# Dense tiles of a graph network's tail spread anew over its relation steps

**Profiler page.** One profiled execution on the slowest core, in us unless ns is written; L12 is line 12 of the kernel. 1 busy time (PEld: TensorE's weight loads), 2 busy tenths in 40 slices (PEclk: granted clock), 3 DMA queues, 4 the chain that ended last, 5 costly groups with the idle time before them and its releaser, 6 DMA issues. The chain is left out here.

```text
span 2771.8 us, 56699 instructions
## 1 busy us (share of the span) xinstructions
PE 2425.6 (88%) x14347; PEld 1809.1 (65%) x14347; DVE 1798.7 (65%) x6151; ACT 1374.8 (50%) x5453; POOL 1718.1 (62%) x1824
## 2 busy tenths in 40 slices
PE   2798999897999999899969999977777899999995
PEld 0786878784555555444438888865555677777775
DVE  2556655754555555333348888868888788888885
ACT  0111111113555555444424444437888777777773
POOL 0777767753444444477747777747777477777534
PEclk9999999998999999999989999989999999999995
DMA  4776857676888888677867787756666666766652
GB/s 149 188 208 164 219 153 216 183 197 188 266 267 268 267 266 267 186 216 219 234 198 213 226 233 230 227 168 169 174 177 171 164 191 190 194 180 187 183 151 60
DMA packets 544538, 554.89 MB, mean 200 GB/s; under 512 B 173850, under 2 KB 388089, under 8 KB 543379
## 3 DMA queue, kind: packets, MB, share of 16 engines
q1 hardware_dynamic: 345969, 340.35, 40.4%
q10 hardware_dynamic: 143520, 150.69, 17.9%
q0 software_dynamic: 54848, 61.56, 10.5%
HBM read 338.40 MB, written 215.16 MB: 200 GB/s over the span
## 5 line engine op out<-in xcount | busy, mean ns | idle before, releaser
L1358 POOL DMA_INDIRECT layer_Z<-agg,layer_idx x196 | 186.3, 951 | 270.2 <-DMA layer_Z<-x_src 221.5
L876 ACT ACTIVATE sums_xT<-sums_pRel,b_pair 128x256 f32<-128x256 f32 x196 | 92.6, 473 | 471.6 <-PE sums_pRel L940 461.5
L2401 POOL DMA_INDIRECT out<-tail_M,out_idx x196 | 198.0, 1010 | 134.5 <-issue 128.7
L1487 DVE BATCH_NORM_STATS2 statD<-layer_pH 128x512 f32 (+1 forms) x196 | 136.7, 697 | 218.4 <-PE layer_pH L1383 218.4
L2377 POOL DMA_INDIRECT tail_A<-agg,tail_ue x228 | 218.1, 957 | 91.3 <-issue 75.5
L1794 PEld LDWEIGHTS tail_pU<-U_h,tail_dh 128*128 128x128 f32 x1568 | 240.5, 194 | 21.7
L859 POOL DMA_INDIRECT sums_Z<-in_x,sums_dst_i x196 | 200.6, 1023 | 79.5 <-issue 62.2
L2389 POOL DMA_INDIRECT tail_M<-msg_by_rel,rel_pos x196 | 190.6, 972 | 87.1 <-issue 57.6
L1794 PE MATMUL tail_pU<-U_h,tail_dh 128*128 128x128 f32 x1568 | 241.5, 277 | 0.0
L1779 PE MATMUL tail_dH<-tail_dh,tail_Wr1s 128*128 128x512 f32 x392 | 213.5, 628 | 31.8 <-DVE tail_dh L1870 29.5
L1790 PE MATMUL tail_pU<-U_x,tail_xT 128*128 128x256 f32 (+1 forms) x784 | 238.3, 386 | 1.3 <-DVE tail_dh L1870 1.2
(11 more groups left out here) (367 smaller groups left out, 6553.1 us busy)
## 6 DMA issues: line engine op xcount, KB each, us to landing
h_dense<-layer_h0d SPq DMA_DIRECT2D x195, 256.0 KB, 3.7
tail_dh<-h_dense ACTq DMA_DIRECT2D x187, 256.0 KB
layer_run_dst_tile<-dst_flat SPq DMA_DIRECT2D x98, 256.0 KB
h_dst<-bn_h SPq DMA_DIRECT2D x98, 256.0 KB
sums_xd<-in_x SPq DMA_DIRECT2D x195, 128.0 KB
xT_dense<-sums_xT ACTq DMA_DIRECT2D x195, 128.0 KB
layer_xT<-xT_dense SPq DMA_DIRECT2D x195, 128.0 KB
out<-tail_o SPq DMA_DIRECT2D x195, 128.0 KB
```

Of the source, the lines that this page charges most:

```text
L1358: eng.indirect_dma_start(Z[:, slot, j, IN:P], None, agg0, bass.IndirectOffsetOnAxis(ap=idx[:, slot, j:j + 1], axis=0))\
L2401: eng.indirect_dma_start(out, bass.IndirectOffsetOnAxis(ap=out_idx[:, t:t + 1], axis=0), M[:, t, :], None, bounds_check=N_NODES - 1, oob_i ...
```

**Old kernel.**

| | before |
|---|---|
| median of the timed runs | 2772.16 us |
| the profiled execution: time / span | 2773.47 us / 2771.8 us |
| PE busy | 2425.6 us, 88% |
| PE weight loads | 1809.1 us, 65% |
| DVE busy | 1798.7 us, 65% |
| ACT busy | 1374.8 us, 50% |
| POOL busy | 1718.1 us, 62% |
| ACT busy from 2040 to 2080 us (relation steps) | 32.80 of 40 us |
| POOL busy from 2040 to 2080 us | 29.47 of 40 us |
| PE busy from 2400 to 2440 us (sum steps) | 37.98 of 40 us |
| ACT busy from 2400 to 2440 us | 29.20 of 40 us |

**Reference program.**

```python
def sage_conv(x, src, dst, Wl, Wr, b):
    n = x.shape[0]
    agg = jax.ops.segment_sum(x[src], dst, num_segments=n)
    deg = jax.ops.segment_sum(jnp.ones((src.shape[0],), x.dtype), dst, num_segments=n)
    agg = agg / jnp.clip(deg, 1.0)[:, None]
    return agg @ Wl.T + x @ Wr.T + b
...
h = jax.nn.relu(batchnorm(sage_conv(x, src, dst, Wl0, Wr0, b0), g0, be0)); res = h
h = jax.nn.relu(batchnorm(sage_conv(h, src, dst, Wl1, Wr1, b1), g1, be1)) + res
x = _layernorm(x + sage_conv(h, src, dst, Wl2, Wr2, b2))
# second layer: one weight for each relation, mean over incoming edges
msg_r = (x[src] @ rel_weight[r]) * (edge_type == r)[:, None]     # summed over r into dst
out = segment_sum(msg, dst) / max(in_degree, 1) + x @ self_weight + bias
return _layernorm(x + out)
```

**Patch.** Before, steps 0 to 59 have one dense tile each and later ones three each. After it, steps 0 to 53 have one, one and two tiles in turn (72 tiles), steps 54 to 59 have none, and steps from 60 on have three each. With `FIRST_SUM` = 62, `EARLY` is 60; with `R_GROUPS` = 57, `DRAIN` is 54.

```diff
             EARLY = FIRST_SUM - 2
 
+            DRAIN = R_GROUPS - 3
+
             def first_tile(G):
-                return G if G < EARLY else EARLY + 3 * (G - EARLY)
+                return min(G, DRAIN) * 4 // 3 + 3 * max(0, G - EARLY)
 
             def tiles(G, ahead):
 
```

**After the run.** Slower: a run takes 0.92% more time than it did.

The changed kernel takes 2799.62 us (median of four runs, 2796.3 to 2803.49) against 2773.7 us for the kernel before, timed beside it. The ratio is 1.0092, 95% interval 1.0075 to 1.011: slower by 26 us. The range that was forecast ended at 2799.

The account below looks back on a forecast made before the run. The prediction took ScalarE to bound the relation steps. Added tiles +51.8 us, emptied steps -14 and shorter sum steps -22.7 gave +15 us, that is 2787 us, with a range of 2775 to 2799.

Parts of the forecast that it names:

- In the relation steps ScalarE has no slack: Relation steps: ScalarE was taken as the limiting engine, with squares of one dense tile every 5.17 us and no usable gap.
- 18 x 2.88 = 51.8 us: Relation steps 0 to 53: 18 added dense tiles, each 2.88 us of ScalarE time, were to cost 51.8 us more.
- 14 us less: Steps 54 to 59 without tiles: 11 us to the last gather's landing plus 9 for the chain, 20 instead of 34.
- 5.67 us each, 22.7 us less: Sum steps: dense work ends four steps sooner, each saving 5.67 us of GpSimd's idle time before scatters, 22.7 us less.
- The way to the other side: Relation-step gaps absorb a fifth per added tile (39 us), light steps save 18, sum steps 27: 2766 us; faster, chance 0.11.

**Why the prediction was right in direction and wrong in size.**

**The main cause.** The loss is in relation steps 0 to 53. They took 61.9 us more for 18 added dense tiles, 3.44 us a tile, because every step is one relay of handovers through VectorE, TensorE and ScalarE, and a second tile adds 3.27 us to a lap of 5.16. Laid end to end, the rows of a lap with one tile are TensorE's transposes and first product (1.3 us), VectorE's operations on the tile and its aggregate (2.7), ScalarE's root (0.3) and VectorE's norm factors and copy of the messages (0.9), which releases TensorE again: 5.2 us, and 8.4 with two tiles. The sum steps gave back only 25.0 us and the emptied steps 3.9, with 3.7 just behind them (in the profiled pair: +0.7 + 61.9 - 3.9 - 3.7 - 25.0 = +30.0 us; in the medians +25.9). With the 18 tiles added and the six steps left full, the kernel was as slow (2803.5 us, ratio 1.0096); with only the six steps emptied it was slower by 0.14%.

Against the forecast of +15 us the profiled pair shows +30.0: the tiles cost 10.1 us more than forecast and steps 54 to 59 gave back 10.1 less, the sum steps gave back 2.3 more and the stretch just behind the emptied steps 3.7, which was not in the sum. The sign was right partly by luck: any limit in the relation steps that the added tiles pass through gives a loss, and the one that was named was not it.

**"In the relation steps ScalarE has no slack": wrong, the first step that failed.** It was read from ScalarE's squares of a dense tile, which come every 5.17 us, and from the gap before them that its own load issues fill. With one activation of 0.49 us taken from every dense tile of the changed kernel (one run), ScalarE was busy 174.5 instead of 191.4 us of 240, and the median step of two tiles stayed at 8.43 us, that of one at 5.16. That ScalarE ended its work just when VectorE's moments came was a tie, not a limit, as the timeline of the kernel before shows: ScalarE's normalisation and VectorE's last operation on the moments end at the same time, 2145.3 us.

```profile
2143.89 1.42 ACT L2459 ACTIVATE tail_x<-tail_A,tail_std 128x64 f32<-128x64 f32 x4
2145.11 0.21 DVE L2508 TENSOR_SCALAR tail_mv<-tail_mv 128x4 f32<-128x4 f32 x1
2145.35 0.21 ACT L2454 ACTIVATE tail_std<-tail_mv 128x4 f32<-128x4 f32 x1
```

By contrast a mere reordering moved the time: both tiles ahead of the relation work made the step of two tiles 9.29 us, where 9.4 was forecast from the handovers, and the kernel 1.018 of before. In the kernel without that activation, VectorE's copy of the messages put ahead of its two norm factors shortened the 54 steps by 12.7 us (one run of each). ScalarE is a part of the relay all the same: in a step of two tiles its load issues take 0.9 us of the lap and its squares and root of the second tile 2.3 of 8.4. What was taken away from it, the shift, lies beside these links.

The Trainium skill, page "Perfetto Trace Analysis", section "Identifying the Most-Contended Engine", says to find the engine with the highest occupancy and to optimize this one first. Here ScalarE had it in the relation steps, 0.84 of the time before and 0.80 in the changed kernel, where VectorE had 0.75, and cutting ScalarE's work there moved no step: the measurement decides, and it goes by the handovers.

**"18 x 2.88 = 51.8 us": mis-sized, 61.9.** The trace of the changed kernel holds one step of 10.12 us; with the relation loads put ahead of the dense stores these steps took 57.7 us more than before, with the six steps left full 58.9. The price of a tile was taken from a stretch of dense tiles alone. Behind relation work the second tile costs 3.27 us in its own step. With it comes a knock-on: TensorE idles 2.20 us behind such a step, where it idles 1.54 behind a plain one, and 10 of the 16 steps that follow (steps 6 to 53) took 5.85 us or more instead of 5.03. Before, 4 of the 47 steps 6 to 52 did. In all of these steps the granted clock of the first 2.2 us was 0.50 to 0.80, and in the step of 10.12 us too; over the 240 us from 1900 it fell from 0.97 to 0.94. Of its two levels, 2.4 and 1.2 GHz, TensorE was thus more often at the lower one. The Trainium skill, page "TensorE: Matmul & The Clock Gate", Part 1, says that the gate follows how busy TensorE has been; this trace agrees, with the lower level behind 10 of 16 idle times of about 2.20 us and, before, behind 4 of 47 of at most 1.72.

**"Without tiles" steps 54 to 59 take 20 us, "14 us less": wrong, 27.1 us, 3.9 less.** (The forecast counted from ScalarE's squares in step 54, 34 us before; the measured figures count from VectorE's sum of group 54, 31.0 us before. From the sum of group 53 it was 38.9 us before and 35.6 changed.) The forecast let the last relation gather start in step 53. It needs its rows of edges first, and SyncE issued that load behind the stores of both dense tiles: GpSimd waited 9.5 us for it. With the load issued ahead of the stores the stretch fell from 27.1 to 22.7 us, but the stretch behind it grew by 2.6 and the kernel as a whole took 2798.8 us, no clear gain over 2799.6. The chain behind the last sum (norm, transpose, product, store) took 12.7 us in the changed kernel, 11 to 13 in every kernel with these steps emptied, and not 9.

**"5.67 us each, 22.7 us less" in the sum steps: right, 25.0 us.** Full sum steps have a median of 11.9 us and those without dense tiles 6.0, in both kernels; four of them changed kind.

**The way to the other side** had the relation steps absorb a part of the added tiles, so that these cost 39 us. That is a quarter less than 51.8 and not the fifth that was named, and the steps absorbed nothing: they took 57.7 us more at the least.

TensorE's wait for VectorE's copy stands in the kernel's own code. As read from there, its reason is the layout: the transposes lie in the same PSUM bank as a half of the products of the messages. The Trainium skill, page "PSUM — Partial Sum Buffer", section "PSUM bank collisions raise a hardware error", says to guard accesses of different engines by bank (strictly, by bank and quadrant) and not by address. No run here shows it; a layout that puts the transposes in a bank of their own and so cuts this link wasn't tried.

**What to carry to other kernels.**

When work is moved between steps that several engines walk through in order, cost it by the loop of handovers: add up the rows from one release of an engine to its next. An engine whose gaps are all filled can be a tie; take a little of its work away and see whether the period moves. The price of a tile in a stretch of its own (2.88 us here) need not be its price between other work (3.27 us and the knock-on). And look at what stands ahead of a load in its engine's program: here SyncE first waited for two stores' results, and the gather that needed the load stood 9.5 us.

**What was not expected of the hardware.**

In the changed kernel TensorE's granted clock dropped after an idle time of 2.19 to 2.48 us in 10 of 16 cases (nine of them show in the dense matmul pairs, 1.13 to 1.92 us against 1.02). In the kernel before it dropped in 4 of the 47 steps 6 to 52, after 1.54 to 1.72 us, and not in the others, most of which had 1.53 to 1.58 us. Which of the idle times are followed by a drop the trace doesn't explain. The 27 us with almost no dense work ran at a granted clock of 0.56.
